# Fused scores and row maxima, unnormalised masked exponentials, and GpSimd's part of the layer norm in a six-layer graph network

### What is the reference?

```python
h = jnp.maximum(_layernorm(x), 0.0)                    # ahead of GAT, DIR_A, DIG_A, GRAPHORMER
# GAT (beta, mask) and GRAPHORMER (adjacency as bias), per head:
scores = q @ k.T / sqrt(HD) + beta * adj               # GRAPHORMER: / sqrt(D) + adj
scores = jnp.where(adj > 0, scores, -9e15)             # GAT only
out = jax.nn.softmax(scores) @ v
# DIR, twice:
delta = jnp.exp(u) * adj
ctx = (delta / (delta.sum(-1, keepdims=True) + 1e-10)) @ h_lin
h = jax.nn.relu((ctx - mean) / (std + 1e-3) * ln_a + ln_b)
# DIG, twice:
delta = jax.nn.softmax(h @ h.T / sqrt(D)) * adj
attn = delta / (delta.sum(-1, keepdims=True) + 1e-10)
ctx = (attn * upper) @ hl + diagonal(attn) * hs + (attn * lower) @ hr
h = jax.nn.relu((ctx - mean) / jnp.sqrt(var + 1e-12) * ln_w + ln_b)
```

### What was edited?

The score scale is moved into the edge terms (adjacency, mask and beta are multiplied by it), and each of the 12 heads of a score stage gets one VectorE instruction that adds the edge term, scales, and takes the row's extremum at the same time; the negated scores go on, and ScalarE's exponential takes them with scale -1. The four instructions for three heads each and the three reductions of the exp stage go. In the DIR and DIG layers the masked exponentials go to the transposition undivided, and the row sum enters the layer norm behind the context product. In the plain layer norm GpSimd adds the epsilon and makes the shift, which VectorE did. The strings with the order of the stages are written anew (VectorE's norm and exp stages are no longer in its order).

```diff
+UNSCALED = {GAT: WS * WS * HD ** 0.5, GRAPHORMER: WS * WS * D ** 0.5}
...
                     nc.gpsimd.affine_select(out=AT[s][:, 1, 0], in_=AF[s][:, 0],
                                             **keep_above).then_inc(done[s]["masked"], 1)
+                    if layer == DIG_B:
+                        nc.gpsimd.tensor_scalar(A[s][:, 0], A[s][:, 0], UNSCALED[GRAPHORMER], None,
+                                                ALU.mult).then_inc(done[s]["edged"], 1)
...
-                    wait_for(pool, r, s, "handed", step, 2)
+                    wait_for(pool, r, s, "handed", step, 1)
+                    nc.gpsimd.tensor_scalar(VE[s][:, i:i + 1], MV[s][:, i, 1:2], 1e-5, None,
+                                            ALU.add).then_inc(done[s]["root"], 1)
+                    wait_for(pool, r, s, "root", step, 0)
                     nc.gpsimd.tensor_tensor(RS[s][:, i:i + 1], VE[s][:, i:i + 1], powers[:, 0, 0:1],
                                             ALU.pow).then_inc(done[s]["root"], 1)
+                    wait_for(pool, r, s, "root", step, 1)
+                    nc.gpsimd.tensor_scalar(NM[s][:, i:i + 1], RS[s][:, i:i + 1], MV[s][:, i, 0:1], -1.0, ALU.mult,
+                                            ALU.mult).then_inc(done[s]["shift"], 1)
                 elif name == "scores":
 
                     if i > 0:
                         wait_for(pool, r, s, "sums", ("scores", layer, i - 1), C + 1)
-                    wait_for(pool, r, s, "scored", step, HPC - 1)
                     for c in range(C):
                         some = slice(HPC * c, HPC * (c + 1))
+                        wait_for(pool, r, s, "scored", step, HPC * c + HPC - 1)
                         nc.gpsimd.tensor_tensor(PARTS[s][:, some], T[s][:, i, some, 0:P // 2], T[s][:, i, some, P // 2:P],
                                                 ALU.add).then_inc(done[s]["sums"], 1)
                     wait_for(pool, r, s, "sums", step, C - 1)
...
                                             ALU.add).then_inc(done[s]["sums"], 1)
                 elif name == "context":
 
+                    if layer in (DIG_A, DIG_B):
+                        wait_for(pool, r, s, "total", ("soft", layer, None))
+                        nc.gpsimd.tensor_scalar(SR[s][:, i:i + 1], SD[s][:, i:i + 1], SD[s][:, i:i + 1], 1e-12, ALU.mult,
+                                                ALU.mult).then_inc(done[s]["root"], 1)
                     wait_for(pool, r, s, "squares", step)
                     if layer in (DIR_A, DIR_B):
 
...
                         nc.gpsimd.tensor_tensor(VE[s][:, i:i + 1], VE[s][:, i:i + 1], powers[:, 1, 0:1],
                                                 ALU.pow).then_inc(done[s]["root"], 1)
                         wait_for(pool, r, s, "root", step, 1)
-                        nc.gpsimd.tensor_scalar(VE[s][:, i:i + 1], VE[s][:, i:i + 1], 1e-3, None,
-                                                ALU.add).then_inc(done[s]["root"], 1)
+                        nc.gpsimd.tensor_scalar(VE[s][:, i:i + 1], VE[s][:, i:i + 1], 1e-3, SD[s][:, i:i + 1], ALU.add,
+                                                ALU.mult).then_inc(done[s]["root"], 1)
                         wait_for(pool, r, s, "root", step, 2)
                         nc.gpsimd.tensor_tensor(RS[s][:, i:i + 1], VE[s][:, i:i + 1], powers[:, 2, 0:1],
                                                 ALU.pow).then_inc(done[s]["root"], 1)
                     else:
-                        nc.gpsimd.tensor_scalar(VE[s][:, i:i + 1], SS[s][:, i:i + 1], 1.0 / D, 1e-12, ALU.mult,
+                        wait_for(pool, r, s, "root", step, 0)
+                        nc.gpsimd.tensor_scalar(VE[s][:, i:i + 1], SS[s][:, i:i + 1], 1.0 / D, SR[s][:, i:i + 1], ALU.mult,
                                                 ALU.add).then_inc(done[s]["root"], 1)
-                        wait_for(pool, r, s, "root", step, 0)
+                        wait_for(pool, r, s, "root", step, 1)
                         nc.gpsimd.tensor_tensor(RS[s][:, i:i + 1], VE[s][:, i:i + 1], powers[:, 0, 0:1],
                                                 ALU.pow).then_inc(done[s]["root"], 1)
                 elif name == "finish":
...
                 elif name == "context":
                     if layer in (DIR_A, DIR_B):
                         wait_filled(act, r, s, step)
-                        src = bank_of(r, s, step)[:, 0:D]
+                        wait_for(act, r, s, "total", ("soft", layer, None))
+                        nc.scalar.activation(SQUARED[s], bank_of(r, s, step)[:, 0:D], ACT.Square, scale=SR[s][:, i:i + 1],
+                                             accum_out=SS[s][:, i:i + 1]).then_inc(done[s]["squares"], 1)
                     else:
                         wait_for(act, r, s, "mixed", step)
-                        src = HN[s][:, i]
-                    nc.scalar.activation(SQUARED[s], src, ACT.Square,
-                                         accum_out=SS[s][:, i:i + 1]).then_inc(done[s]["squares"], 1)
+                        nc.scalar.activation(SQUARED[s], HN[s][:, i], ACT.Square,
+                                             accum_out=SS[s][:, i:i + 1]).then_inc(done[s]["squares"], 1)
                 elif name == "norm":
 
-                    wait_for(act, r, s, "shift", step)
+                    wait_for(act, r, s, "shift", ("stats", layer, i))
                     if layer == GAT and i == 0 and r > 0:
                         act.wait_ge(stored[s], 16 * r)
                     nc.scalar.activation(HN[s][:, i], X[s][:, i], ACT.Identity, bias=NM[s][:, i:i + 1],
...
                 elif name == "exp":
 
                     g, c = i
-                    wait_for(act, r, s, "scored", step)
+                    wait_for(act, r, s, "scored", ("scores", layer, g), HPC * c + HPC - 1)
                     if layer == GRAPHORMER:
                         wait_for(act, r, s, "sums", ("scores", layer, g), c)
                     for h in range(HPC * c, HPC * (c + 1)):
                         last = nc.scalar.activation(T[s][:, g, h], T[s][:, g, h], ACT.Exp, bias=MX[s][:, g, h:h + 1],
-                                                    accum_out=SM[s][:, g, h:h + 1])
+                                                    scale=-1.0, accum_out=SM[s][:, g, h:h + 1])
                     last.then_inc(done[s]["exped"], 1)
                 elif name == "split":
 
...
-                    hand_over(nc.vector.tensor_scalar(B0[s], a, 0.0, MASKED, ALU.is_le, ALU.mult), r, s, step, 0)
+                    hand_over(nc.vector.tensor_scalar(B0[s], a, 0.0, MASKED * UNSCALED[GAT], ALU.is_le, ALU.mult), r, s, step, 0)
                     nc.vector.scalar_tensor_tensor(out=B0[s], in0=a, scalar=beta_col[:, 0:1], in1=B0[s],
                                                    op0=ALU.mult, op1=ALU.add)
                 elif name == "stats":
...
                                 GRAPHORMER: ("residual", DIG_B, i)}[layer]
                         wait_for(v, r, s, "x_added", last)
                     hand_over(nc.vector.bn_stats(ST[s][:, i], X[s][:, i]), r, s, step, 0)
-                    hand_over(nc.vector.bn_aggr(MV[s][:, i], ST[s][:, i]), r, s, step, 1)
-                    nc.vector.tensor_scalar(VE[s][:, i:i + 1], MV[s][:, i, 1:2], 1e-5, None,
-                                            ALU.add).then_inc(done[s]["handed"], 1)
-                elif name == "norm":
-
-                    wait_for(v, r, s, "root", ("stats", layer, i))
-                    nc.vector.tensor_scalar(NM[s][:, i:i + 1], RS[s][:, i:i + 1], MV[s][:, i, 0:1], -1.0, ALU.mult,
-                                            ALU.mult).then_inc(done[s]["shift"], 1)
+                    nc.vector.bn_aggr(MV[s][:, i], ST[s][:, i]).then_inc(done[s]["handed"], 1)
                 elif name == "turn":
                     wait_for(v, r, s, "high", step)
                     nc.vector.scalar_tensor_tensor(out=HS[s][:, D:2 * D], in0=HN[s][:, i], scalar=0.0, in1=HS[s][:, 0:D],
...
                 elif name == "scores":
 
                     edge = B0[s] if layer == GAT else A[s]
-                    scale = (1.0 / HD ** 0.5 if layer == GAT else 1.0 / D ** 0.5) / (WS * WS)
-                    heads = T[s][:, i].rearrange("p (c h) k -> p c h k", h=HPC)
-                    for h in range(HPC):
-                        wait_filled(v, r, s, step, h)
-                        nc.vector.scalar_tensor_tensor(
-                            out=heads[:, :, h, :], in0=bank_of(r, s, step, h)[:, 0:D].rearrange("p (c k) -> p c k", c=C),
-                            scalar=scale, in1=edge[:, i, :].unsqueeze(1).broadcast_to((P, C, P)), op0=ALU.mult,
-                            op1=ALU.add).then_inc(done[s]["scored"], 1)
-                elif name == "exp":
-
-                    g, c = i
-                    some = slice(HPC * c, HPC * (c + 1))
-                    wait_for(v, r, s, "scored", ("scores", layer, g), HPC - 1)
```

(106 more changed lines are left out.)

11 lines of the change are left out of this document (4 added, 7 removed).

### Where does the old version spend its time?

One profiled execution on the slowest core, in us unless ns is written; L12 is line 12 of the kernel. 1 busy time (PEld: TensorE's weight loads), 2 busy tenths in 40 slices (PEclk: granted clock), 3 DMA queues, 4 the chain that ended last, 5 costly groups with the idle time before them and its releaser, 6 DMA issues. The chain is left out here.

```text
span 2827.8 us, 85379 instructions
## 1 busy us (share of the span) xinstructions
PE 2684.8 (95%) x32384; PEld 2018.8 (71%) x32384; DVE 2458.8 (87%) x6758; ACT 1940.5 (69%) x6754; POOL 1410.7 (50%) x2331
## 2 busy tenths in 40 slices
PE   5789999999999999999999999999999999999996
PEld 4567777777777777777777777777777777777764
DVE  7878888889888888889889889888899889888885
ACT  7557676676677776676676776776776676766653
POOL 1745554554544554554554544554555544544553
PEclk9999999999999999999999999999999999999998
DMA  7322332233232332332233332333233233332320
GB/s 204 103 50 54 58 66 56 57 65 60 52 65 55 58 65 56 56 66 58 55 65 61 55 61 60 59 60 58 57 63 65 49 62 62 57 58 54 56 40 23
DMA packets 546322, 175.69 MB, mean 62 GB/s; under 512 B 513664, under 2 KB 545664, under 8 KB 545664
## 3 DMA queue, kind: packets, MB, share of 16 engines
q1 hardware_dynamic: 536704, 157.64, 30.2%
q10 hardware_dynamic: 9216, 12.59, 1.3%
HBM read 31.72 MB, written 12.58 MB: 16 GB/s over the span
## 5 line engine op out<-in xcount | busy, mean ns | idle before, releaser
L991 PE MATMUL bank<-w_hi,ht 128*128 128x384 f16 x3840 | 1041.9, 327 | 0.3 <-DVE t L920 0.3
L991 PE MATMUL bank<-ht,w_hi 128*128 128x128 f16 x9216 | 823.7, 220 | 41.7 <-DMA ht<-qk 34.0
L991 PEld LDWEIGHTS bank<-ht,w_hi 128*128 128x128 f16 x9216 | 722.7, 98 | 117.0 <-issue 66.9
L991 PE MATMUL bank<-ht,w_lo 128*128 128x128 f16 x4608 | 800.1, 220 | 0.0
L991 PE MATMUL bank<-w_lo,ht 128*128 128x384 f16 x1920 | 627.5, 327 | 0.0
L729 ACT ACTIVATE t<-t,few 128x128 f32<-128x128 f32 x1536 | 595.9, 398 | 7.7 <-POOL qk L602 1.9
L991 PEld LDWEIGHTS bank<-w_hi,ht 128*128 128x128 f16 x3840 | 379.4, 99 | 229.8 <-issue 3.5
L991 PEld LDWEIGHTS bank<-ht,w_lo 128*128 128x128 f16 x4608 | 453.7, 98 | 0.0
L588 POOL TENSOR_TENSOR h<-h,row 128x384 f32<-128x384 f32 x256 | 258.2, 1009 | 173.7 <-DVE h L970 173.6
L593 POOL TENSOR_TENSOR few<-few,powers 128x1 f32<-128x1 f32 x256 | 141.5, 553 | 380.8 <-DVE few L828 380.5
L720 ACT ACTIVATE qk<-bank 128x256 f16<-128x256 f32 x576 | 210.1, 377 | 167.5 <-PE bank L991 167.4
(11 more groups left out here) (123 smaller groups left out, 5398.8 us busy)
## 6 DMA issues: line engine op xcount, KB each, us to landing
x<-in_x_dram SPq DMA_DIRECT2D x64, 192.0 KB, 2.3
out_dram<-h ACTq DMA_DIRECT2D x64, 192.0 KB, 1.9
ht<-qk SPq DMA_TRANSPOSE x384, 2.8
w_hi<-in_weights_dram SPq DMA_DIRECT2D x9, 576.0 KB, 5.0
w_lo<-in_weights_dram SPq DMA_DIRECT2D x8, 576.0 KB, 5.3
adj<-in_adj_dram SPq DMA_DIRECT2D x64, 64.0 KB, 2.2
row<-in_rows_dram SPq DMA_DIRECT2D x1, 1920.0 KB, 9.7
row<-in_rows_dram SPq DMA_DIRECT2D x1, 1536.0 KB, 10.9
```

Source lines behind the costliest of these rows:

```text
L991: m = nc.tensor.matmul(out, a, b, start=(first and n == 0), stop=(last and n == 3 * len(left) - 1))
```

### What were the times without the change?

| | before |
|---|---|
| time, median of 3 runs | 2837.81 us (2836.07 to 2843.9) |
| span of the profiled execution | 2827.8 us |
| TensorE (PE) busy | 2684.8 us, 95% |
| VectorE (DVE) busy | 2458.8 us, 87% |
| ScalarE (ACT) busy | 1940.5 us, 69% |
| GpSimd (POOL) busy | 1410.7 us, 50% |
| PE busy, 200 to 800 us | 588.40 of 600 us |
| PE busy, 800 to 1400 us | 589.36 of 600 us |
| PE busy, 1400 to 2000 us | 589.02 of 600 us |
| PE busy, 2000 to 2600 us | 585.93 of 600 us |
| mean granted clock of TensorE | 0.991 |

### What happened to the run time?

The edit cost 3.2% of the run time.

The kernel after takes 2932.18 us (median of 4 runs, 2922.75 to 2932.5) against 2837.11 us before (4 runs); the ratio is 1.0324, with a 95% interval of 1.0305 to 1.0343. The prediction was 2814 us.

The account below looks back on a forecast made before the run. TensorE was taken to bound the kernel. About 20 to 25 us off its waits, and a few us either way at the ends, gave 2814 us, range 2785 to 2848.

Parts of the forecast that it names:

- GpSimd takes more small work, at 50% busy, without harm: On GpSimd: it takes more small work, at 50% busy, and no harm was expected.
- TensorE sets the time, and its products don't change: TensorE, 98% busy in the middle 2,400 us, bounds the kernel; only part of its 143 us idle can be given back.
- The norm's chain makes one crossing fewer, so the operand copies start earlier: Layer norm: one crossing to GpSimd, not two; of TensorE's 41.0 us waiting for the transposed operand perhaps 5 go.
- The division taken off the path saves 15 to 20 us: Ahead of the attention's transposition: the 0.29 us division leaves the path, saving 15 to 20 of TensorE's 24.9 us wait.
- A score stage of 2.7 to 3.5 us in place of 3.9 us: On VectorE: twelve fused instructions replace four instructions and three reductions, taking 2.7 to 3.5 us where about 3.9 us went.
- a looser VectorE: VectorE, 87% busy, becomes looser without the division and small steps, which can shorten other waits a little.
- score banks that come free late: Four score banks free after about 2.3 us, not 0.5: TensorE could lose 51 us, giving 2866 us; slower overall: 0.22.
- a few us at the ends: At the span's two ends the new order fills and drains otherwise: a few us either way.

### Why was the prediction wrong?

The prediction forecast 2814 us and the kernel takes 2932.18 us. The step that failed is the sentence that GpSimd takes more small work, at 50% busy, without harm: it put this cost at nothing. This cost is the main cause of the measured outcome. With GpSimd's two new instructions of the norm left out and given to no other engine, the kernel after took 2856.11 us, 76 of the 95 us less. In the order of before, moving the norm's epsilon and shift to GpSimd alone cost 96.5 us (2931.2 us), and two idle instructions of the same forms on GpSimd, with the norm left where it was, cost 93 us (2929.72 us).

GpSimd was not short of time: it has 50% of the span to spare before and 41% after. But it takes its stages in a written order, and with the norm moved alone its stage of the norm grew from 0.54 us to 1.24 us. What stands behind it belongs to other streams: a chain of four small instructions for a root that VectorE needs, and bias additions that TensorE needs. In the stretch looked at, another stream's chain started 0.8 us late and took 2.55 us in place of 1.88 us, VectorE stood 0.78 us for it, and TensorE 0.65 us. Such chains started more than 0.25 us late once in 128 times before, 60 times with the norm moved alone, 56 times in the kernel after and 5 times with the two instructions left out. A share of busy time says nothing of this; what counts is whether the stage that comes next on that engine waits already when the one ahead of it ends, and in the stretch of before its input came just then.

Point by point:

- TensorE sets the time, and its products don't change: right. Its idle time, 143 us, could also grow, and it grew to 218 us; the prediction looked at what of it could be given back.
- The norm's chain makes one crossing fewer, so the operand copies start earlier: wrong. ScalarE's wait ahead of the norm went from 21.7 us to 162.8 us. The shift now stands at the end of three instructions on GpSimd, and with two of them left out this wait was 28.0 us; the new order has a part in it, as with all the new instructions in the order of before it was 76.0 us. TensorE's wait for the transposed operand is 39.7 us where it was 41.0 us.
- The division taken off the path saves 15 to 20 us: the wait went as described, with this part alone from 24.9 us to 6.1 us, but the kernel gained 6 us (2828.62 us, ratio 0.9975). In the kernel after the wait at this place is 57.6 us, for the second cause below.
- A score stage of 2.7 to 3.5 us in place of 3.9 us: the duration was nearly right (2.6 us), and so was a looser VectorE. That this shortens waits was wrong. Alone, in the old order, the fused scores cost 48 us (2882.91 us) though VectorE had 140 us less to do. The 3.9 us were no one block: the three reductions lay elsewhere in VectorE's order, where waits for them came to 4.2 us, and the block that became longer, 2.54 us for 1.87 us from its start to the next instruction's, lay ahead of the low half of a projection, for which TensorE then waited 0.61 us in the stretch looked at and 45.7 us in all.
- The other side, named in the prediction, was score banks that come free late. In the trace with the fused scores alone TensorE waited 1.2 us in all for the score instructions. The way to the slower side was another one.
- The new order was put down to a few us at the ends. It gives 40 us: with all the new instructions in the order of before the kernel takes 2972.57 us. With the extrema left out and a score stage of four instructions, the kernel after gains only 15 us (2916.79 us), which suggests that this order has absorbed most of what the scores cost, but not what GpSimd costs.

There is a second cost in the kernel after, and it came with the new order, not with the instructions. The multiplication of the exponentials with the mask, ahead of the transposition, is 0.28 us by its median and took 1.00 us beside GpSimd's bias addition of 1.00 us. Its mean is 303 ns before, 289 ns with all the new instructions in the order of before, and 415 ns in the new order; TensorE's wait for it is 6.9 us in that run and 57.6 us after. With that addition replaced by fills in the directed layers, the kernel after took 2876.42 us, 56 us less. The fills were also some 0.4 us shorter, and how much of the gain is due to that was not measured. As the kernel before has the same addition and was not run with fills, it isn't shown how much of the 56 us is a loss by the change. The Trainium skill's page "SBUF — State Buffer", section "Who interferes with whom", says that a VectorE instruction with two SBUF inputs contends with a GpSimd instruction that reads SBUF, and that this contention is an exclusive lock, in which the order of issue decides which of the two stands. The trace agrees: the multiplication started 0.15 us behind the addition and ended 0.15 us after it.

What stays open is what moving the norm cost in the new order. Putting its two instructions back on VectorE gave only 14 us (2918.48 us), with the norm's stage at places chosen for the experiment; leaving them out altogether gave 76 us, and that also made the norm itself shorter. These runs don't tell the cost of the move more closely than that. In the run that gave 14 us the other streams' chains started late only 3 times in 128, so it isn't shown that GpSimd's order alone makes the 76 us in the new order; in the order of before, the idle instructions show it for 93 of the 96.5 us. Whether better places on VectorE would give more wasn't tried.

### What carries over to other kernels?

When work moves to an engine with time to spare, look in its timeline at the stage that stands behind the new work: if that stage was ready before its turn, every addition delays it, and whoever waits for it. In a kernel whose engines all take stages in a fixed order, time taken off one engine is worth only what is gained at the place where it lay. And before an instruction is made longer or shorter, ask what the fixed order puts right behind it.

### What did the runs show of the hardware?

- An instruction of GpSimd on a single column is not cheap: in the stretch with the norm moved alone, 0.22 and 0.26 us for an addition and a multiplication and 0.57 us for a power, with about 0.1 us between dependent ones. These three, for 128 numbers, took 1.24 us of GpSimd's order.
- VectorE's fused instruction with a row extremum, 128 columns with one input from PSUM, starts every 0.21 or 0.22 us in the run with the fused scores alone, though one lasts 0.28 us, and the accumulator's read of 0.08 us starts together with the next one.
- Small instructions of GpSimd become longer too. In the run with the norm moved alone, the first and third instruction of the root chain had means of 432 and 449 ns, where before they had 274 and 303 ns; in the stretch looked at, the first took 0.55 us, from 1431.59 us, while VectorE was at an instruction with two SBUF inputs from 1431.33 to 1432.05 us. That the one caused the other was not tried.
